# Four inner decoder layers: from a loop to straight-line code, with the late stages issued in another order

## The edit

The loop over the inner layers becomes a Python loop, so the program holds the body four times, and the barrier at the end of the body is gone. Two sets of semaphores are used in turn by even and odd layers; to fit them, the nine semaphores of the three norms become three, whose counts run on through the six half-norms of a layer in the order `norm_at`. Each layer's block still ends as every block does.

In the late stages, TensorE, ScalarE and VectorE take some items in another order. The turn of the first half's cross-attention output and its projection (`turn_out2`, `project2`) come earlier, the last cross-attention product (`context_out(3)`) and its copy come ahead of the first up-projection, the last hidden tile of the first half comes ahead of the second projection's sum, and the turn for the next layer (`turn_next`) comes behind the last up-projection. The maximum and the subtraction of a cross-attention tile are two functions now, and the maximum of tile 1 and the scaling of the second norm go ahead of the subtraction of tile 1.

```diff
@@ -242,7 +242,7 @@
 
     FIRST, EACH, count = 110, 24, 0
 
-    LONG = 158
+    LONG, LONG_EACH = 158, 49
 
     def __init__(self, nc, first=None):
         self.nc, self.sems = nc, []
@@ -284,11 +284,6 @@
 
     def bank(self, n, count=1):
         return self.ps[:, n * CH:(n + count) * CH]
-
-    @contextmanager
-    def last_of_body(self):
-        yield
-        self.nc.all_engine_barrier()
 
 
     def start(self):
@@ -1593,7 +1588,6 @@
                         link(dve, s_chain, n, dve.tensor_tensor(one[:, :], one[:, :], two[:, :], ALU.mult))
                         link(dve, s_chain, n, dve.tensor_scalar(allow[:, :, :].rearrange("p t q -> p (t q)"), one[:, :], -1.0, -NEG, ALU.add, ALU.mult))
             w, wff = Pack(wa, awhere), Pack(wf, fwhere)
-            of_layer = lambda name, n: self.dram[name][bass.ds(n, 1), :, :].rearrange("o p n -> (o p) n")
             self.norm(y, self.nrm, self.xT, layer=False, eps=1e-6, weight=w["n1"])
             with self.sb("V32", [P, NT, H, VW]) as V:
                 with Phase(nc) as ph:
@@ -1603,10 +1597,10 @@
                         def _(pool):
                             pool.memset(V[:, :, :, HD:HD + 1], 1.0).then_inc(s_v, 1)
                             pool.memset(V[:, :, :, HD + 1:VW], 0.0).then_inc(s_v, 1)
-                with nc.Fori(0, LAYERS) as layer, self.last_of_body():
-                    wff.source = of_layer("inner_ffn", layer)
-                    w.source = of_layer("inner_attn", layer + 1)
-                    self.inner_layer(y, w, wff, wm, allow, V)
+                for layer in range(LAYERS):
+                    wff.source = self.dram["inner_ffn"][layer, :, :]
+                    w.source = self.dram["inner_attn"][layer + 1, :, :]
+                    self.inner_layer(layer, y, w, wff, wm, allow, V)
 
             self.norm(y, self.nrm, None, layer=False, eps=1e-6)
             with Phase(nc) as ph:
@@ -1627,7 +1621,7 @@
         with self.sb("turned_probs", [P, 4 * B * S]) as turned_probs:
             yield halves, turned_probs
 
-    def inner_layer(self, y, w, wff, wm, allow, V):
+    def inner_layer(self, layer, y, w, wff, wm, allow, V):
 
         nc = self.nc
         c = self.c
@@ -1663,8 +1657,8 @@
 
         turned = lambda t: [("probs", t, g, "act") for g in range(2)]
         ring2 = [("turn_out", 1, 0, "act"), ("project", 1, 0, "dve"), *turned(0), ("turn_norm", 1, 0, "act"), *turned(1),
-                 ("query", 1, 0, "act"), *turned(2), *turned(3), *turned(4), *turned(5), ("turn_out2", 0, 0, "act"),
-                 *turned(6), ("project2", 0, 0, "dve"), *turned(7), ("turn_norm2", 0, 0, "act"), ("turn_out2", 1, 0, "act"),
+                 ("query", 1, 0, "act"), *turned(2), *turned(3), *turned(4), ("turn_out2", 0, 0, "act"), *turned(5),
+                 ("project2", 0, 0, "dve"), *turned(6), *turned(7), ("turn_norm2", 0, 0, "act"), ("turn_out2", 1, 0, "act"),
                  ("project2", 1, 0, "dve"), ("turn_norm2", 1, 0, "act"), ("turn_next", 0, 0, "act")]
         ring2_at = {item[:3]: m for m, item in enumerate(ring2)}
         ring2_count = [sum(o[3] == item[3] for o in ring2[:m + 1]) for m, item in enumerate(ring2)]
@@ -1678,7 +1672,7 @@
                 self.sb("QTc", [P, B * S]) as QTc, self.sb("Kxc", [P, H // 2, B * SC]) as Kxc, \
                 self.sb("nmax", [P, 4, 4]) as nmax, self.sb("rsum", [P, 2, ROWG, 4]) as rsum, self.sb("nmaxX", [P, 2, H]) as nmaxX, \
                 self.sb("rsumX", [P, 2, HALVES, H]) as rsumX, self.sb("ms", [P, 3, NT]) as ms, self.sb("var", [P, 3, NT]) as var, \
-                self.sb("rstd", [P, 3, NT]) as rstd, Phase(nc, Phase.LONG) as ph:
+                self.sb("rstd", [P, 3, NT]) as rstd, Phase(nc, Phase.LONG + Phase.LONG_EACH * (layer % 2)) as ph:
 
             terms = region[:, 0:2048].rearrange("p (n a k) -> p n a k", n=2, a=2)
             KQT = region[:, 2048:4096].rearrange("p (n k) -> p n k", n=2)
@@ -1712,9 +1706,7 @@
             s_cscores, s_cmax, s_sub, s_cexp, s_cturn = ph.sem("c_scores"), ph.sem("c_max"), ph.sem("c_sub"), ph.sem("c_exp"), ph.sem("c_turn")
             s_taken5 = {"act": ph.sem("c_ring_taken_act"), "dve": ph.sem("c_ring_taken_dve")}
             s_cout, s_cot, s_cback, s_crec, s_con = ph.sem("c_out"), ph.sem("c_out_copied"), ph.sem("c_turned_back"), ph.sem("c_rec"), ph.sem("c_out_normalised")
-            s_var = [ph.sem(f"var_{k}") for k in range(3)]
-            s_rstd = [ph.sem(f"rstd_{k}") for k in range(3)]
-            s_norm = [ph.sem(f"norm_{k}") for k in range(3)]
+            s_var, s_rstd, s_norm = ph.sem("var"), ph.sem("rstd"), ph.sem("normalised")
             s_up, s_silu, s_hid, s_down, s_added = ph.sem("up"), ph.sem("silu"), ph.sem("hidden"), ph.sem("down"), ph.sem("ffn_added")
 
             rows2 = lambda g: slice(g * SC, (g + 1) * SC)
@@ -1723,7 +1715,8 @@
             obank, rbank = self.bank(6), self.bank(7)
 
 
-            turn_of = lambda k, ch: ch if k < 2 else 1 - ch
+
+            norm_at = {key: m for m, key in enumerate([(2, 1), (0, 0), (0, 1), (1, 0), (1, 1), (2, 0)])}
 
             def ring_free(eng, m):
                 eng.wait_ge(s_taken4[ring[m][3]], ring_count[m])
@@ -1751,7 +1744,7 @@
                     for ch in range(NCH):
                         if ch == 1:
                             for t in range(G, NT):
-                                pe.wait_ge(s_norm[2], t - G + 1)
+                                pe.wait_ge(s_norm, G * norm_at[2, 1] + t - G + 1)
                                 last = pe.transpose(self.bank(7)[:, (t - G) * P:(t - G + 1) * P], nrm[:, t, :], c["ident"])
                             last.then_inc(s_first, 1)
                             pe.wait_ge(s_xT, 1)
@@ -1859,7 +1852,7 @@
 
                     def turn_norm(bank, ch, k):
                         for t in range(G * ch, G * ch + G):
-                            pe.wait_ge(s_norm[k], G * turn_of(k, ch) + t - G * ch + 1)
+                            pe.wait_ge(s_norm, G * norm_at[k, ch] + t - G * ch + 1)
                             last = pe.transpose(bank[:, (t - G * ch) * P:(t - G * ch + 1) * P], nrm[:, t, :], c["ident"])
                         return last
 
@@ -2021,16 +2014,16 @@
                     context_turn(4)
                     context_back(1)
                     context_scores(7)
+                    on_the_way("turn_out2", 0)
                     context_turn(5)
-                    on_the_way("turn_out2", 0)
+                    on_the_way("project2", 0)
                     context_out(2)
                     context_turn(6)
                     context_back(2)
-                    on_the_way("project2", 0)
                     context_turn(7)
                     on_the_way("turn_norm2", 0)
+                    context_out(3)
                     up(0, 0)
-                    context_out(3)
                     up(0, 1)
                     context_back(3)
                     up(0, 2)
@@ -2041,9 +2034,9 @@
                     on_the_way("turn_norm2", 1)
                     up(1, 0)
                     up(1, 1)
-                    on_the_way("turn_next", 0)
                     up(1, 2)
                     up(1, 3)
+                    on_the_way("turn_next", 0)
                     down(1)
 
                 @block.scalar
@@ -2166,15 +2159,15 @@
                     context_ot(1)
                     context_probs(4)
                     context_exp(6)
+                    on_the_way("turn_out2", 0)
                     context_probs(5)
                     context_exp(7)
-                    on_the_way("turn_out2", 0)
                     context_ot(2)
                     context_probs(6)
                     context_probs(7)
                     on_the_way("turn_norm2", 0)
+                    context_ot(3)
                     silu(0, 0)
-                    context_ot(3)
                     silu(0, 1)
                     silu(0, 2)
                     on_the_way("turn_out2", 1)
@@ -2182,15 +2175,15 @@
                     on_the_way("turn_norm2", 1)
                     silu(1, 0)
                     silu(1, 1)
-                    on_the_way("turn_next", 0)
                     silu(1, 2)
                     silu(1, 3)
+                    on_the_way("turn_next", 0)
 
                 @block.gpsimd
                 def _(pool):
                     def rsqrt(k, ch):
-                        pool.wait_ge(s_var[k], turn_of(k, ch) + 1)
-                        pool.tensor_tensor(rstd[:, k, tiles_of(ch)], var[:, k, tiles_of(ch)], c["minus_half"][:, tiles_of(ch)], ALU.pow).then_inc(s_rstd[k], 1)
+                        pool.wait_ge(s_var, norm_at[k, ch] + 1)
+                        pool.tensor_tensor(rstd[:, k, tiles_of(ch)], var[:, k, tiles_of(ch)], c["minus_half"][:, tiles_of(ch)], ALU.pow).then_inc(s_rstd, 1)
 
                     rsqrt(2, 1)
                     for ch in range(NCH):
@@ -2202,7 +2195,7 @@
                         ks = slice(b * SC, (b + 1) * SC)
```

(31 more changed lines are left out.)

## The computation

```python
for l in range(N_LAYERS):                       # 4
    h = rmsnorm(x, n1[l])
    q, k, v = split(h @ Wqkv[l].T + bqkv[l])    # q and k are rotated
    x = x + merge_heads(sdpa(q, k, v, causal_bias)) @ Wo[l].T + bo[l]
    h2 = rmsnorm(x, n2[l])
    qc = split_heads(h2 @ Wq_c[l].T, H)
    kc, vc = split(memory @ Wkv_c[l].T)
    x = x + merge_heads(sdpa(qc, kc, vc, cross_bias)) @ Wo_c[l].T
    h3 = rmsnorm(x, n3[l])
    x = x + silu(h3 @ Wg[l].T) * (h3 @ Wu[l].T) @ Wd[l].T
return rmsnorm(x, nf)
```

## Baseline

| what | value |
| --- | --- |
| time, median of 3 runs | 1776.11 us (1769.34 to 1779.09) |
| the profiled execution | 1770.37 us, span 1768.5 us |
| TensorE busy (PE) | 1342.1 us, 76% of the span |
| VectorE busy (DVE) | 1101.3 us, 62% |
| ScalarE busy (ACT) | 774.3 us, 44% |
| GpSimd busy (POOL) | 319.4 us, 18% |
| mean granted TensorE clock | 0.876 of full speed |
| starts of the four inner layers' loads of `w_ffn` | first 346.4, last 888.2 us |

### Profiler output for the unedited kernel

One profiled execution on the slowest core, in us unless ns is written; L12 is line 12 of the kernel. 1 busy time (PEld: TensorE's weight loads), 2 busy tenths in 40 slices (PEclk: granted clock), 3 DMA queues, 4 the chain that ended last, 5 costly groups with the idle time before them and its releaser, 6 DMA issues. The chain is left out here.

```text
span 1768.5 us, 26322 instructions
## 1 busy us (share of the span) xinstructions
PE 1342.1 (76%) x9517; PEld 886.7 (50%) x9517; DVE 1101.3 (62%) x2206; ACT 774.3 (44%) x1682; POOL 319.4 (18%) x299
## 2 busy tenths in 40 slices
PE   6755787488878987798779884967978566977775
PEld 4422444255445654465446542954644364536665
DVE  4677485588638773887477756237858426857332
ACT  2233264176526653665357540326737136123132
POOL 1111025220002000300030002620020340012154
PEclk8888787699989999999989996988989687988878
DMA  2000000100010000000000003840000360010065
GB/s 114 10 14 1 13 1 1 56 1 1 1 37 1 1 1 19 19 1 1 19 19 1 1 19 102 294 140 1 1 12 1 97 189 2 2 49 1 27 217 197
DMA packets 30022, 74.33 MB, mean 42 GB/s; under 512 B 4656, under 2 KB 16048, under 8 KB 29520
## 3 DMA queue, kind: packets, MB, share of 16 engines
q1 hardware_dynamic: 26000, 64.69, 10.7%
q0 software_dynamic: 3904, 8.00, 1.9%
HBM read 65.54 MB, written 7.14 MB: 41 GB/s over the span
## 5 line engine op out<-in xcount | busy, mean ns | idle before, releaser
L2143 ACT ACTIVATE region<-ps,nmax 128x256 f32<-128x256 f32 (+1 forms) x512 | 172.9, 433 | 37.3 <-DVE nmax L2349 35.9
L2349 DVE TENSOR_REDUCE nmax<-ps 128x4 f32<-128x512 f32 (+1 forms) x128 | 121.9, 955 | 48.1 <-PE ps L1815 47.4
L2193 POOL TENSOR_TENSOR rstd<-var,constants 128x4 f32<-128x4 f32 x24 | 24.2, 1009 | 599.6 <-DVE var L2260 599.6
L2308 DVE COPY turned_probs<-ps 128x512 f32<-128x512 f32 x160 | 106.4, 681 | 5.5 <-PE ps L1827 5.5
L1827 PE MATMUL ps<-constants,region 128*128 128x128 f32 x768 | 108.9, 276 | 0.3 <-ACT region L2143 0.2
L457 POOL TENSOR_TENSOR rstd<-var,constants 128x4 f32<-128x4 f32 x30 | 31.9, 1064 | 401.4 <-DVE var L437 328.7
L2532 PE MATMUL ps<-sortedT,expert 128*128 128x128 f32 x672 | 93.9, 292 | 11.0 <-issue 7.1
L1827 PEld LDWEIGHTS ps<-constants,region 128*128 128x128 f32 x768 | 91.8, 142 | 14.3 <-DVE turned_probs L2308 2.1
L2532 PEld LDWEIGHTS ps<-sortedT,expert 128*128 128x128 f32 x672 | 86.5, 205 | 15.2 <-issue 8.4
L1813 PE MATMUL ps<-Kx,Qs 128*128 128x512 f32 x192 | 81.2, 480 | 7.2 <-ACT Qs L2067 5.4
L464 PE MATMUL ps<-identb 128*128 128x512 bf16 x77 | 28.6, 535 | 69.2 <-PEq L2455 24.4
(11 more groups left out here) (411 smaller groups left out, 3237.1 us busy)
## 6 DMA issues: line engine op xcount, KB each, us to landing
expert<-in_L_experts SPq DMA_DIRECT2D x38, 578.0 KB, 5.4
expert<-in_L_experts SPq DMA_DIRECT2D x23, 768.0 KB, 6.1
w_attn<-in_inner_attn SPq DMA_DIRECT2D x10, 385.5 KB, 3.6
normal_rows<-nrm SPq DMA_DIRECT2D x5, 512.0 KB, 3.3
w_L_xattn<-in_L_xattn SPq DMA_DIRECT2D x2, 1056.0 KB, 6.2
gathered<-output_rows SPq DMA_DIRECT2D x4, 512.0 KB, 4.3
selections<-in_selections SPq DMA_DIRECT2D x1, 1856.0 KB, 10.2
w_ffn<-in_inner_ffn SPq DMA_DIRECT2D x4, 384.5 KB, 4.0
```

The costliest lines, as they stand in the source:

```text
L2143: act.activation(pr[:, n % 3, 0:q + 1, j, :], heads4(n)[:, j, :, :], ACT.Exp, bias=nmax[:, n % 4, j:j + 1]).then_inc(s_exp, 1)
L2308: dve.tensor_copy(pT[:, slot_of["probs", n, kb], :, :], self.bank(4 + m % 2)).then_inc(s_taken4["dve"], 1)
L2349: dve.tensor_reduce(nmax[:, n % 4, :], heads4(n), AX.XY, ALU.max, negate=True).then_inc(s_max, 1)
```

## A guess before measuring

TensorE was taken to pace the inner layers, idling at hand-overs and in late stages. Gains of 13, under 1 and 22 us made 36 gross; less 7 for clock and moved waits, 1747 us was predicted, range 1731 to 1763.

## On the chip

The changed kernel takes 1714.75 us (median of 4 runs, 1712.59 to 1720.69) where the kernel before takes 1772.72 us beside it. The profiled execution took 1713.44 us, with a span of 1711.6 us.

What follows compares the result with a forecast made beforehand.

Steps and rivals of the forecast that it cites:

- the clock: Inner layers: denser work runs at a lower granted clock and some waits only move to the next stage; 7 us subtracted.
- the waits in the late stages: Late stages of each inner layer: reordered work removes TensorE's waits, 5.5 us a layer, 22 us in all.
- the earlier projection of the first half's cross-attention: Late stages: issued earlier, it brings the residual sum, norm and first up-projection sooner; 2.3 us a layer.
- the last hidden tile set ahead of a sum: First down-projection: its 3.03 us wait for a hidden tile behind a sum and statistics mostly goes; 2.7 us a layer.
- the turn that no longer comes ahead of the last up-projections: Late stages: the turn is now set ahead of the second down-projection; 0.5 us a layer.
- The hand-over: Between layers: without second barrier and jump back, TensorE starts about 4.3 us earlier, three times; 13 us.
- the last barrier: Behind the last layer: removing the barrier there gains under 1 us.
- The way to a slower kernel: Inner layers: fewer pauses lower the clock from 0.94 to 0.88, costing about 40 us, ending at 1780 us; slower's chance 0.03.

## Looking back

### Why the time fell twice as far as predicted

The prediction was wrong in the sign of one step, the clock, and in the size of another, the waits in the late stages. The main cause of the surprise is the clock: forecast was a loss of up to 7 us, and the change gained some 21 us by it. The sum of the forecast was 29 us, and the four inner layers became 63.6 us shorter; 28 of the 35 us between the two are this step.

**The clock was taken for a price; it was a gain.** The forecast subtracted 7 us because part would be "given back by the clock" and some waits would only move. It took this from two stretches of 15 us, one of a denser layer at 0.83 and one of a later layer at 0.93. Such stretches cut into short dips of the clock; over the whole stage from the layer's start to its first residual sum the two layers had 0.93 and 0.94, and with the change the second has 0.98. Measured, the change raises the clock. TensorE's matmuls run at half speed (1.2 of 2.4 GHz) for a few microseconds behind many of its waits of 2 to 3 us. Of the three long waits in a layer's late stages the change takes one away (3.03 us) and shortens the others from 2.90 to 1.73 us and from 2.49 to 0.44 us. That this is worth more than the waits is shown by a kernel in which nothing was reordered and only two spare matmuls were set ahead of each of the three long waits: it went from 1773.8 to 1761.12 us, its inner layers lost 14.3 us, and the four score matmuls behind one wait went from 1.92 to 1.02 us. A further 6.4 us lies at the hand-overs, by the run that put back only a barrier between the layers. The two together are the 21 us. The Trainium skill, "TensorE: Matmul & The Clock Gate", section "Part 1: The HAM clock gate", says that the clock is set "based on how busy the PE has been recently"; by that rule a filled wait keeps it up, and the traces agree (1.00 in place of 0.88 in that stage).

**The waits in the late stages were under-counted.** The forecast had 5.5 us a layer: 2.3 for the earlier projection of the first half's cross-attention, 2.7 for the last hidden tile set ahead of a sum, and 0.5 for the turn that no longer comes ahead of the last up-projections. To take the clock out, compare two kernels that both ran these stages at 1.00: the changed one, and one with straight-line layers in the old order whose long waits were filled with spare matmuls (1740.45 us). From the second residual sum on, the changed one is shorter by 3.7 us in the cross-attention (27.4 to 23.7), 1.0 in the second half's projection (15.6 to 14.6), 2.6 in the first down-projection (6.9 to 4.3) and 0.4 in the second (13.4 to 13.0): 7.7 us a layer, 31 us in all in place of 22. The hidden tile and the turn came out as forecast. The earlier projection was worth about a microsecond more than its 2.3 us, if 0.3 us of the 3.7 is put down to the scaling that was also set earlier (with only that put back, the stage took 24.0 us at the same clock). The gain of the second half's projection was left out.

**The hand-over was right in its mechanism.** Forecast were 13 us for TensorE's earlier start and under 1 us for the last barrier. TensorE's idle time at the three hand-overs went from 6.07, 5.52 and 5.61 us to 1.26 us each, 13.4 us less. The stages at the hand-over gained 18.0 us, as the clock came on top. With one barrier put back behind each straight-line layer, 9.6 of these return (3.3 the barriers, 6.4 the stages behind them at a lower clock), and TensorE still starts with VectorE; this rests on one profiled execution, as the whole kernel's 1719.42 us can't be told from the changed one's 1714.75. The remaining 8 us are the loop's: in it TensorE began 3.1 to 3.6 us later than VectorE. Some of these 8 us may be clock too, as the eight matmuls behind took 5.22 to 6.47 us there and 3.67 with the change; the two were not separated. The Trainium skill, "Advanced Engine Details and Errata", section "Control Flow Timing", gives some 51 ns for a branch and 108 ns for a compare with one. The traces show far more between the barrier and TensorE's first matmul; what fills that time was not taken apart.

**The way to a slower kernel did not occur.** It had the clock fall because pauses vanish. With straight-line layers and the old order something like it is seen: the pauses between the layers were shorter, and 7 us were lost to a lower clock in two late stages. But the long waits in those stages were still present, and filling them with spare matmuls made the inner layers of the same code 17.6 us shorter.

In sum, of the 63.6 us that left the inner layers some 12 are the barriers and the late start in the loop (forecast 14), 31 waits in the late stages (forecast 22), and 21 clock (forecast a loss of 7).

### What to carry to other kernels

A wait of 2 to 3 us on TensorE in a dense stretch can cost more than itself, because the matmuls behind it may run at half clock. Here twelve such waits, 34 us together, cost another 14.3 us. So read the durations of the matmuls behind each wait before pricing it. If they are doubled, shortening the wait can pay more than its length, and putting spare matmuls into a bank that is overwritten next is a quick test of how much is clock. The parts of a change need not add up then: the straight-line layers and the new order gave 11.7 and 40.0 us of the inner layers' time one by one, and 63.6 us together. And take the clock over a whole stage: a short window shows how it was cut.

### What the runs showed of the hardware that was not expected

Whether the clock falls behind a wait of about 2 us is not settled by its length. With a barrier put back between the layers, TensorE was idle for 1.98 us at two hand-overs; the eight matmuls behind took 5.37 us at the one and 3.67 at the other. A wait of 1.73 us in the cross-attention left the stage at 1.00 in three layers of the changed kernel and stood in a stage at 0.93 in its first. With the scaling put back, 2.90 us went with 0.93 in three layers and 1.00 in the fourth. Behind 1.26 us of idle time the starts of layers two to four of the changed kernel ran at full clock (3.67 us for those eight). A change that moves when the waits fall can therefore move the clock of stages that it doesn't touch, by 7 us here.

The hardware loop over this long body delayed TensorE by 3.1 to 3.6 us beyond VectorE at each pass, while a barrier itself cost 0.7 to 1.1 us.
